# Eight conditions on the products, put ahead of gathers of the first chunk

**Trace summary.** How to read it: one execution, slowest core, us unless ns; L and a number is a source line. 1 busy time by engine, 2 the same in 40 slices (tenths; PEclk the granted TensorE clock), 3 DMA queues, 4 the chain that set the end, 5 groups by cost and what they waited for, 6 DMA issues and landing times.

```text
span 217.7 us, 6053 instructions
## 1 busy us (share of the span) xinstructions
PE 196.1 (90%) x2072; PEld 131.6 (60%) x2072; DVE 174.1 (80%) x159; ACT 150.4 (69%) x1146; POOL 150.2 (69%) x186
## 2 busy tenths in 40 slices
PE   0029899699999989999999999999999999999985
PEld 0007553575758549556786556865677755767874
DVE  0003789679999999999998999979989989897911
ACT  2010268299799957998199896599959978999201
POOL 4777777777777777777777777777788718777300
PEclk9999999969999999999999999999999999999999
DMA  5666656667111111111111111111110000000000
GB/s 190 252 222 223 230 205 223 218 215 229 30 25 29 35 24 29 29 24 32 25 27 32 27 24 34 25 29 30 29 27 6 2 3 0 2 5 0 3 0 3
DMA packets 6432, 15.21 MB, mean 70 GB/s; under 512 B 2689, under 2 KB 2945, under 8 KB 5250
## 3 DMA queue, kind: packets, MB, share of 16 engines
q1 hardware_dynamic: 2306, 10.62, 13.7%
q0 software_dynamic: 4096, 4.20, 9.3%
HBM read 14.82 MB, written 0.00 MB: 68 GB/s over the span
## 4 chain that ended last, share of the span: by engine, by line
PE 79%; POOL 12%; issue 4%; DMA 3%; ACT 1%; DVE 0%; DVEq 0%
PE pu L485 25%; PE pu L477 24%; PE pz L498 13%; POOL emb L284 12%; PE pt L505 6%; PE pt L452 4%; PE pt L517 3%; DMA emb<-in_tbl,idx 3%; PE pu L505 1%; PE pt L527 1%; DMA idx<-in_ids 1%; PE pt L463 1%; PE pu L517 0%; ACT eT L303 0%; DVE zT L421 0%
## 5 line engine op out<-in xcount | busy, mean ns | idle before, releaser
L284 POOL DMA_INDIRECT emb<-in_tbl,idx x128 | 120.9, 945 | 41.1 <-issue 30.2
L312 ACT ACTIVATE turned<-turned 128x64 f32<-128x64 f32 x544 | 130.2, 245 | 1.5 <-DVE turned L389 1.5
L312 ACT ACTIVATION_READ_ACCUMULATOR turned<-turned 128x1 f32 x544 | 104.1, 191 | 0.0
L389 DVE TENSOR_TENSOR turned<-pu,emb 128x1024 f32<-128x1024 f32 x64 | 75.9, 1215 | 8.1 <-PE pu L477 7.8
L407 DVE TENSOR_TENSOR prod<-pu,eT 128x1024 f32<-128x1024 f32 x48 | 57.1, 1216 | 23.4 <-PE pu L485 23.3
L485 PEld LDWEIGHTS pu<-eT,ws 64*128 64x128 f32 x1024 | 64.9, 198 | 11.8 <-issue 10.4
L485 PE MATMUL pu<-eT,ws 64*128 64x128 f32 x1024 | 69.2, 287 | 0.0
L477 PE MATMUL pu<-ws,eT 64*128 64x512 f32 x256 | 65.5, 612 | 0.0
L303 ACT COPY eT<-pt 128x128 f32<-128x128 f32 (+1 forms) x28 | 11.2, 398 | 41.6 <-PE pt L452 41.6
L270 POOL TENSOR_TENSOR turned<-turned 128x512 f32<-128x512 f32 (+4 forms) x45 | 27.3, 607 | 11.4 <-DVE turned L389 8.4
L477 PEld LDWEIGHTS pu<-ws,eT 64*128 64x128 f32 x256 | 21.1, 186 | 16.7 <-issue 15.1
(11 more groups left out here) (24 smaller groups left out, 25.4 us busy)
## 6 DMA issues: line engine op xcount, KB each, us to landing
ws<-in_w SPq DMA_DIRECT2D x8, 1024.0 KB, 5.0
emb<-in_tbl,idx POOLq DMA_INDIRECT x128, 2.4
w1s<-in_w SPq DMA_DIRECT2D x1, 1024.0 KB
zT<-in_dense SPq DMA_DIRECT2D x1, 512.0 KB, 4.1
w2s<-in_w SPq DMA_DIRECT2D x1, 512.0 KB
idx<-in_ids SPq DMA_DIRECT2D x1, 64.0 KB, 1.8
identity<-in_ident SPq DMA_DIRECT2D x1, 64.0 KB, 1.8
w3s<-in_w SPq DMA_DIRECT2D x1, 1.0 KB
```

The lines of the kernel that those rows point to most:

```text
L284: nc.gpsimd.indirect_dma_start(out=emb[:, c % EC, x, :], out_offset=None, in_=tables[x], in_offset=bass.IndirectOffsetOnAxis(ap=idx[:, c, ...
L312: i = nc.scalar.activation(t, t, ACT.Copy, accum_out=zB[:, b // NT % 2, b % NT * 16 + v:b % NT * 16 + v + 1])
L389: nc.vector.tensor_tensor(turned[:, b % RB, :, :].rearrange("p (x f) i -> p x (f i)", x=2), u.rearrange("p x s i -> p x (s i)"), e, ALU.mu ...
```

**Timings so far.**

| what | us |
|---|---|
| time, median of 3 runs (263.34 to 263.77) | 263.56 |
| span of the profiled execution | 217.7 |
| PE busy (TensorE matmuls) | 196.1 |
| DVE busy (VectorE) | 174.1 |
| ACT busy (ScalarE) | 150.4 |
| POOL busy (GpSimd) | 150.2 |
| PE idle ahead of transposes, until gathered rows landed, 7 times | 17.5 |

**Reference program.**

```python
e = jnp.stack([tbl_0[ids[:, 0]], ..., tbl_31[ids[:, 31]]], axis=1)   # 512 x 32 x 64
pw = jnp.einsum('bpi,pij->bpj', e[:, ids_x, :], L0_rec_w)
z = jnp.einsum('bpj,bpj->bp', pw, e[:, ids_y, :])                    # 512 x 496
h = jnp.concatenate([z, dense_ctx], axis=1)
h = jnp.maximum(h @ W_top1 + b_top1, 0.0)
h = jnp.maximum(h @ W_top2 + b_top2, 0.0)
y = h @ W_top3
```

**Modification.** From the 17th gather of the first chunk on, every second gather gets a wait on `u_ready`. The keys of the new table are the gathers counted from 0; the entry for gather 14 is zero and gives no wait. Nothing else differs.

```diff
+UNITS_BEFORE = {14: 0, 16: 1, 18: 2, 20: 3, 22: 5, 24: 7, 26: 8, 28: 10, 30: 12}
...
                     if c:
 
                         pool.wait_ge(u_ready, (c - 1) * NU + x + 1)
+                    elif UNITS_BEFORE.get(x):
+
+                        pool.wait_ge(u_ready, UNITS_BEFORE[x])
                     if c >= EC and x == 0:
```

**Predicted.** The prediction took the gathers to bind the kernel until about 42 us, then TensorE's chain of waits. With no gather moved, 263.56 us plus 0.0 to 0.1 for met waits gave 263.6 us, range 262.8 to 264.2 us.

**Effect.** About level: a run takes 0.44% less time than it did.

With the change the kernel takes 262.50 us (median of 20 runs, 261.77 to 263.41) against 263.65 us before (median of 20, 261.23 to 265.37). The ratio is 0.9956 with a 95% interval from 0.9942 to 0.9971: faster by 0.44%, about 1.2 us. The profiled execution of after took 262.0 us, and its span is 260.1 us.

A forecast was written before the change was run, and what follows sets the result against it.

The forecast's parts named there:

- every wait finds its count reached: At the first chunk's eight waits: the units asked for are already done, so no gather moves and no idle time changes.
- margins of 2.8 to 3.7 us: Time to spare at the waits: 17th gather 3.7 us, 25th 3.3 us, 31st at least 2.8 us, the others between.
- the gathers bound the first 42 us: Until about 42 us GpSimd's gathers, one every 1.25 us, bind the kernel, not an engine's arithmetic.
- a gather held back lengthens the end one for one: Around the transpose at 42.33 us: holding back a gather needed there would lengthen the end nearly one for one.
- a wait already met costs next to nothing: Six waits ahead of the 28th gather: under 0.02 us each, under 0.12 us together.

**Why the prediction was wrong.**

The forecast was no change, 263.6 us with a range of 262.8 to 264.2 us; measured were 262.50 us, a ratio of 0.9956 (0.9942 to 0.9971) to the kernel before. The change was expected to hold no gather at all; that it holds three, and what follows from this, was not foreseen.

**The step that failed: "every wait finds its count reached".** It was read from margins of 2.8 to 3.7 us between units and gathers in a trace whose span is 217.7 us. The executions that are timed span about 260 us and are of another kind: in a second trace of the kernel before, with a span of 261.9 us, VectorE's second product (its multiplication of the second finished unit) starts at 48.77 us, where the short trace has it at 21.00 us. In the trace of the change the waits ahead of the 19th, 25th and 31st gather are not met and hold GpSimd for 2.39, 2.04 and 1.86 us; in two later traces that keep the eight waits it is the 21st in place of the 19th. The sign was at hand: a span of 217.7 us beside a time of 263.56 us leaves 46 us; the full traces, taken later, leave 1.9 us (263.8 against 261.9 us). A slip that changed nothing: the other five waits were said to have margins between 2.8 and 3.7 us, while the short trace gives them 4.3 to 5.0 us.

**The step that the gathers bound the first 42 us, and that a gather held back lengthens the end one for one.** In the timed executions it is nearly the other way round. While GpSimd issues gathers without a break, 1.25 us apart, VectorE comes to a stop, and TensorE and ScalarE stand still or run only single instructions. Before, the first stop lasts from about 21 to 48.8 us. In the seven traces with a span of 256 us or more the first stop, where there is one, and every stop of over 15 us end 1.7 to 5.0 us after the last gather of the row. Holding a gather back lets the other engines run.

**The step that a wait already met costs next to nothing.** This held: the 17th gather (23.02 us), whose wait is met, has 0.30 us ahead of it, as its neighbour without a wait.

**The main cause of the 1.2 us.** The three pauses break the row, so the first stop ends at 27.4 instead of 48.8 us: a lead of 21.4 us at VectorE's second product, and of 17.2 us at its fifteenth. Nearly all of that is given back in one piece. With the first chunk's gathers out, those of the second chunk find their counts reached, because TensorE is now ahead; 17 gathers in an unbroken row from 45.89 to 66.85 us bring a second stop of 15.74 us, and the sixteenth product starts at 70.00 us against about 71.3 us before. What is left is 1.3 us there and 1.8 us in the two spans (261.9 and 260.1 us).

Why so little is left can be counted. In the traces with a long stop, GpSimd blocks at the first gather of the second chunk whose unit is not yet signalled. With one product begun that is after 33 gathers (end 43.81 us before), with 15 it is after 47 (end 66.85 us after); with only the wait ahead of the 19th gather kept it was after 37, with five begun. 14 more units cost 14 more gathers at 1.25 us, 17.5 us, and the three pauses add 5.4 us (2.39 + 2.04 + 1.86 less three ordinary gaps of 0.30 us): 22.9 of the 23.0 us between the two ends. TensorE, once free, needs about as long for thirteen units: before, the fifteenth product follows the second by 70.18 - 48.77 = 21.4 us. So a stop early or a stop late brings the kernel to the same place near 70 us: the sixteenth product starts at about 71.3 us before, at 70.00 us with the change and at 69.91 us with the one wait. That the two costs come so close is a matter of this kernel's numbers.

**What shows it.** Breaking up the second row as well, by holding the second chunk's gathers 13 units more (and the later chunks' 8 and 6), took the second stop away: the sixteenth product started at 53.49 us, and the kernel took 258.03 us, a ratio of 0.9769 (0.9743 to 0.9794) to before. The same holding without the change left the first stop in place (19.26 us of VectorE idle, until 46.93 us) and took 271.77 us (1.0331). So the holding helps only where the first row is broken up too, and it has a price of its own: in both runs it cost about 10 us in the second chunk and 3 us in the third. Moving the 2 MB of layer weights and dense values out of the second stop changed neither the stop (15.84 us) nor the time (262.47 us, a ratio of 0.9948). With only the wait ahead of the 19th gather kept, the first stop ended at 27.0 us and a stop of 20.04 us came between 34 and 54 us, in the next unbroken row; the ratio was 0.9976 (0.9948 to 1.0005). With pauses for the gathers' own landings, no unit being waited for, the first stop did not come at all (longest idle time 4.58 us between 21 and 50 us); the next long row brought a stop of 19.91 us, until 73.48 us, and the kernel was slower than before by a ratio of 1.0119.

What stays open: by which path a row of gathers holds the other engines, what begins a stop at the gather where it begins, where the 0.5 us between 1.3 and 1.8 us comes from, and why the execution of 217.7 us ran without a stop although its gathers too followed each other every 1.25 us from 2.81 us on.

**What to carry to other kernels.**

Before margins are read from a trace, set its span beside the time: where they differ by far more than in other traces of the same program, take another trace first. A wait that frees engines early gains only what the next queue does not take back; follow one piece of work, such as the nth product, through both traces and see where the lead goes. In this kernel a long row of gathers on GpSimd that ran far ahead of their users was not free, though each brings only 128 rows of 64 values. Where such a row stands beside idle engines, try spreading it to the pace at which the data are used, over all stages and not only the first, and look at each stage for what it costs: spread too late, the gathers here took back 13 of 16.5 us.

**What the runs showed of the hardware.**

Unbroken rows of gathers on GpSimd coincide with stops of the other engines in all seven traces with a span of 256 us or more; the trace of 217.7 us has the row without a stop. In three of them the long stop after a pause sets in 6 or 7 gathers into the row (the row from 45.89 us with the change, VectorE idle from 54.3 us; the row from 27.24 us with one wait alone, idle from 34.1 us; the row from 46.69 us with pauses for landings, idle from 53.6 us).

In a stop single instructions can still get through: with the change TensorE starts 65.01, 67.12 and 69.21 us, 2.1 us apart, and ScalarE is busy 6.79 us of the 17 us from 53 us on; most of these gaps end in what the profile calls issue, no semaphore that it shows. In the long stop of the kernel before none get through from 28 to 48 us. With the layer weights moved away, the stop lasts while the DMA engines are nearly idle (25 GB/s from 48 to 70 us), and no code is loaded from 0 to 49 us in the kernel before.

The Trainium skill, Runtime: NRT & Kernel Launch, Instruction fetch mechanics, states that an engine's instruction memory is refilled in blocks of 16 KiB and that the cost of crossing into the next block is mostly hidden. The 0.28 MB in 17 packets of one code queue agree with that size; the 0.11 MB in 13 packets of the other are about half of it each, and what a crossing costs no run here shows.

A stop also costs TensorE's clock. In the trace of 261.9 us before the change, the granted clock over 28 to 48 us, with no matmul, is 0.50, the 1.2 GHz level, and still 0.50 right after the stop, where eight matmuls of two units took 3.79 us at 49.53 us; eight of the same form took 1.99 us at 61.92 us, with the clock at 1.00, the 2.4 GHz level.
